# A routed expert network: one gather of two rows a token, or two gathers and an addition on GpSimd

## The chip, the cores and the metric

The kernel runs on one core of a Trainium2 chip. The metric is the device time of one execution in microseconds (us), the median of several runs. The core has TensorE (matmuls into PSUM), VectorE, ScalarE and GpSimd, SyncE that only issues DMAs, and 16 DMA engines that all queues share. GpSimd works through its instructions in order and can't reach PSUM.

## The reference, cut to what matters

`x` is 2 x 1024 tokens of 256 values. Each batch mixes eight weight matrices into one, which makes the rows that the experts see. A gate picks one of eight experts for each token, and the expert's output is added to `x`.

```python
masked_w = weight * mask[None, :, :]
w_bot = jnp.einsum('bg,got->bot', y, masked_w)
xf = (jnp.einsum('bnt,bot->bno', x, w_bot) + bias).reshape(-1, d)
top1 = jnp.argmax(xf @ gate_w.T + gate_b, axis=-1)
for e in range(n_experts):                       # 8 experts, 256 -> 1024 -> 256
    h = jax.nn.relu(xf @ w1[e].T + b1[e])
    out = out + jnp.where((top1 == e)[:, None], h @ w2[e].T + b2[e], 0)
result = x + out.reshape(b, s, d)
```

## The kernel before, in words

**Stages.** First the mixed weights are made and transposed; then TensorE computes the 16 tiles of 128 rows (`rows`, L804, copied out by ScalarE at L497) and the gate logits. SyncE stores the rows to a DRAM tensor `both_rows` of 2048 x 512 values, whose left half holds the computed rows (L339) and whose right half a copy of `x`, made by one DRAM to DRAM copy that ScalarE issues (L489). VectorE meanwhile works out the routing (L636 to L705): the tokens are sorted by expert, each expert's are padded to full tiles of 128 slots, and `tok_of_slot` says which token stands in which slot. An empty slot has a number out of bounds and is skipped by the DMAs. With these inputs there are 21 slot tiles (at least 16, at most 23); below, *slot i* is slot tile i.

**A slot.** Gather, transpose (`turn_x`, L892, 2 matmuls), high and low half of x in 16 bits (`x_hi` on ScalarE, `x_lo` on VectorE), layer 1 (48 matmuls, L909) onto a PSUM bank that ScalarE has filled with b1 (`seed_h`), `h_hi` on ScalarE and `h_lo` on VectorE, layer 2 (24 matmuls, L925) onto a bank that ScalarE has filled with b2 (`seed_y`, L527), and `y_out` on VectorE (L741), which adds the scaled result to the token's row of x in the buffer. The scatter writes that buffer to the output. Values and weights are split into a high and a low 16 bit part, so each product takes three matmuls.

**Order on each engine.** The engines run lists of their own, tied by semaphores. TensorE in slot i: `turn_x(i+1)`, `layer1(i)`, `layer2(i-1)`. VectorE in slot i: copy of the next w1 (L712), `x_lo(i+1)`, `y_out(i-2)`, splits of weights (low parts, L628), `h_lo(i)`. ScalarE in slot i: `x_hi(i+1)`, high parts of weights (L505), `seed_h(i+1)`, `h_hi(i)`, `seed_y(i)`, which waits for `y_out(i-2)` as the bank has two copies. Ahead of the first slot TensorE runs 26 matmuls on constants (L844, L886), which also mark the PSUM banks as written.

**GpSimd.** After its share of the splits it waits for the stored rows and the routing, issues `gather(0)` to `gather(3)`, and then for each i `gather(i+4)` and `scatter(i)` (L442 to L444). A gather brings 512 values a slot, both rows of a token, into one of six buffers (`RING`) of `rows_in`; from the seventh on it waits until the scatter of six slots before has landed. `scatter(i)` waits for `y_out(i)`.

**Weights.** SyncE loads chunks of 512 KB, eight at the start; after the landing of the second gather it goes on with two in flight, and puts the load of b2 (1024 KB, to all partitions) behind the first two (L354 to L366). Every chunk has its own place, so the stream waits for nobody later on.

**Loops.** The slots 0 and 1 and those from 14 on are written out, the 12 between run as a loop with as many slots in its body as there are buffers: two turns of six (`slot_tiles`, L300). From slot 16 on each piece stands under a branch on the number of slots used. GpSimd's list is written out in full.

Of the kernel before, what the change touches and what calls it, by code (L numbers as in the profile page):

```python
# [28 lines left out]
ALU = mybir.AluOpType  # L29
# [7 lines left out]
P = 128  # L37
B, S, D = 2, 1024, 256
E, H, G = 8, 1024, 8
TOK = B * S  # L40
# [19 lines left out]
RING = 6  # L60
GATHERED = 4
# [13 lines left out]
def build(nc, x_t, x_rows, cond_y, cond_w, cond_mask, cond_bias, gate_t, gate_b, w_all, b1, b2, out):  # L75
    both_rows = nc.dram_tensor("both_rows", [TOK, 2 * D], F32, kind="Internal").ap()
    with ExitStack() as ctx:
# [103 lines left out]

        rows_in = sb("rows_in", [P, RING, 2 * D])
        xg, res = rows_in[:, :, 0:D], rows_in[:, :, D:2 * D]
# [34 lines left out]
        y_seeded = sem("y_seeded")  # L218
# [22 lines left out]
        x_stored = sem("x_stored")  # L241
        stored = [sem(f"stored{n}") for n in range(RING)]
        xT_ps = sem("xT_ps")
# [71 lines left out]
        def _(sp):  # L315
# [19 lines left out]
            def store_rows(n):  # L335

                t, end = STORES[n]
                sp.wait_ge(rows_ready, end)
                sp.dma_start(both_rows[t * P:end * P, 0:D].rearrange("(t p) d -> p t d", p=P),  # L339
                             xf[:, t:end, :]).then_inc(rows_stored[n], 16)  # L340
# [32 lines left out]
        def _(pool):  # L373
# [29 lines left out]
            g.memset(rows_in[:, :, :], 0.0).then_inc(pool_step, 1)  # L403
# [18 lines left out]
            def gather(i):  # L422
                if i >= RING:
                    pool.wait_ge(stored[i % RING], 16 * (i // RING))
                g.indirect_dma_start(rows_in[:, i % RING, :], None, both_rows, token(i),  # L425
                                     bounds_check=TOK - 1, oob_is_err=False).then_inc(x_in[i % RING], 16)
# [6 lines left out]
            pool.wait_ge(pool_step, 3)  # L433
# [3 lines left out]
            pool.wait_ge(x_stored, 16)  # L437
            for i in range(GATHERED):
                gather(i)
            pool.wait_ge(experts_known, 1)  # L440
            used = load_used(pool)
            for i in range(SLOT_TILES):  # L442
                if_used(pool, used, i + GATHERED, lambda: gather(i + GATHERED))
                if_used(pool, used, i, lambda: scatter(i))  # L444
# [4 lines left out]
        def _(act):  # L449
# [22 lines left out]
            def high(n):  # L472
                act.wait_ge(landed, n + 1)
                if n >= AHEAD:
# [14 lines left out]
            act.dma_start(both_rows[:, D:2 * D].rearrange("(t p) d -> p t d", p=P),  # L489
                          x_rows.rearrange("(t p) d -> p t d", p=P)).then_inc(x_stored, 16)  # L490
# [36 lines left out]
            def seed_y(i, b, e):  # L527

                if late(i, 2):
                    act.wait_ge(y_ready, i - 1)  # L530
                a.mul(ps_y[b], b2_all[:, bass.ds(e, 1), :].rearrange("p a n -> p (a n)"),  # L531
                      WSCALE * WSCALE).then_inc(y_seeded, 1)

# [16 lines left out]
            def tile(i, b, r, turn, plan):  # L550
# [5 lines left out]
                if not late(i, 1):  # L556
                    act.wait_ge(ld_b2, 16)
                if_used(act, used, i, lambda: seed_y(i, b, plan.expert))
# [5 lines left out]
        def _(dve):  # L564
# [176 lines left out]
            def y_out(i, b, r):  # L741
                dve.wait_ge(y_ps, i + 1)
                v.scalar_tensor_tensor(res[:, r, :], ps_y[b], 1.0 / (WSCALE * WSCALE), res[:, r, :],  # L743
                                       ALU.mult, ALU.add).then_inc(y_ready, 1)
# [39 lines left out]
        def _(pe):  # L784
# [99 lines left out]
            keep_clock_up(20)  # L884
            for bank in range(1, 7):
                last = t_.matmul(psum[:, bank, :], ones_h[:, :], ones_h[:, :].unsqueeze(1).to_broadcast([P, 4, P]),  # L886
                                 start=True, stop=True)
# [27 lines left out]
            def layer2(i, b):  # L915
                e = pe.value_load(tile_expert[0:1, bass.ds(i, 1)], min_val=0, max_val=E - 1)
                pe.wait_ge(y_seeded, i + 1)
                for c in range(KH):
# [5 lines left out]
                    for hp, w in ((0, high), (1, high), (0, low)):  # L924
                        last = t_.matmul(ps_y[b], hT[:, b, hp, c * P:(c + 1) * P], w,  # L925
                                         start=False, stop=(c == KH - 1 and w is low), skip_group_check=True)
# [54 lines left out]
```

## Time and profile before

| what | us |
|---|---|
| median of 3 runs | 191.54 (191.07 to 195.81) |
| profiled execution, its own time | 195.81 |
| its span, first to last instruction | 194.1 |
| TensorE busy (L909 62.9, L925 58.5) | 158.7 |
| VectorE busy | 128.7 |
| ScalarE busy | 107.5 |
| GpSimd busy | 79.9 |

The slots begin at 56.88 and the last `y_out` ends at 186.8. The span runs from the first to the last instruction of the profiled execution; its own time adds 1.7 us around it. All rows are of this one execution, which is also the longest of the three runs. In the rows PE is TensorE, PEld its weight loads, DVE VectorE, ACT ScalarE, POOL GpSimd and SP SyncE; a q behind an engine is its instruction queue. L12 is line 12 of the kernel.

### The profile page before, as it was taken

What the parts mean: (1) busy time and instruction counts of PE and PEld (TensorE: products, weight loads), DVE (VectorE), ACT (ScalarE), POOL (GpSimd) and SP (SyncE); (2) the same over time, 40 slices, a digit from 0 to 9 for tenths busy, and PEclk for the clock granted to TensorE, in tenths of its full rate; (3) what the DMA queues carried; (4) which work ended last, traced back from release to release, by engine and by line L of the source; (5) the groups of instructions that cost most, each with busy time, mean ns of one, the idle gap of its engine ahead of it and who ended that gap; (6) DMA issues with size and microseconds to landing.
All of it is one profiled execution on the core that took longest, in us unless ns stands there. A gap on an engine that the chain in (4) does not pass through costs nothing.

```text
span 194.1 us, 6163 instructions
## 1 busy us (share of the span) xinstructions
PE 158.7 (82%) x1768; PEld 135.9 (70%) x1769; DVE 128.7 (66%) x228; ACT 107.5 (55%) x188; POOL 79.9 (41%) x72
## 2 busy tenths in 40 slices
PE   0074999928959999699989695999999999999730
PEld 0024758814449899599889585999999998988630
DVE  0499398998579889879898973768754434453200
ACT  0700775880066998488789493698643564651100
POOL 2197599901840015364336461644324444222120
PEclk9996559995887999999999997999999999999996
DMA  4999988660599568687776676002222211101000
GB/s 90 373 409 412 409 272 290 235 199 0 158 290 403 176 203 254 188 244 217 252 250 211 231 226 209 24 27 71 64 83 83 60 56 40 52 2 38 24 25 6
DMA packets 13753, 33.26 MB, mean 171 GB/s; under 512 B 2587, under 2 KB 6811, under 8 KB 13600
## 3 DMA queue, kind: packets, MB, share of 16 engines
q1 hardware_dynamic: 8272, 24.39, 36.1%
q0 software_dynamic: 2688, 6.30, 10.1%
q10 hardware_dynamic: 2768, 2.26, 3.7%
q8 instruction: 13, 0.21, 0.4%
q14 instruction: 12, 0.10, 0.2%
HBM read 30.06 MB, written 6.95 MB: 191 GB/s over the span
## 4 chain that ended last, share of the span: by engine, by line
PE 45%; DMA 31%; issue 9%; DVE 6%; SPq 2%; DVEq 2%; POOL 1%; ACT 1%; ACTq 0%; POOLq 0%
DMA wsp<-w_all 22%; PE psum L925 17%; PE psum L909 15%; PE psum L816 6%; DMA rows_in<-both_rows,tok_of_slot 4%; DVE stage L583 4%; DMA wsp<-cond_w 3%; PE psum L800 2%; PE psum L829 2%; DMA both_rows<-stage 2%; PE psum L897 1%; POOL out L430 1%; PE psum L792 1%; SPq L328 1%; DVE hT L738 1%
## 5 line engine op out<-in xcount | busy, mean ns | idle before, releaser
L909 PE MATMUL psum<-xs,stage 128*128 128x128 f16 x1008 | 62.9, 225 | 2.5 <-DVE xs L730 2.2
L909 PEld LDWEIGHTS psum<-xs,stage 128*128 128x128 f16 x1008 | 60.8, 101 | 3.7 <-issue 3.4
L925 PE MATMUL psum<-wsp,hT 128*128 x504 | 58.5, 273 | 1.6 <-issue 1.1
L430 POOL DMA_INDIRECT out<-rows_in,tok_of_slot x21 | 22.8, 1087 | 81.8 <-DVE rows_in L743 78.9
L925 PEld LDWEIGHTS psum<-wsp,hT 128*128 128x128 f16 x504 | 47.4, 98 | 8.4 <-issue 2.8
L425 POOL DMA_INDIRECT rows_in<-both_rows,tok_of_slot x21 | 30.1, 1435 | 14.6 <-issue 14.6
L738 DVE SCALAR_TENSOR_TENSOR hT<-psum,hT 128x512 f16<-128x512 f32 x42 | 27.1, 684 | 13.3 <-ACT hT L539 13.2
L628 DVE SCALAR_TENSOR_TENSOR wsp<-wsp x25 | 29.6, 1222 | 6.5 <-ACT wsp L505 6.2
L524 ACT ACTIVATE psum<-b_col 128x1024 f32 x21 | 21.4, 1019 | 18.3 <-PE psum L886 11.0
L505 ACT ACTIVATE wsp<-wsp x25 | 25.2, 1051 | 3.5 <-issue 2.3
L516 ACT ACTIVATE xs<-psum,bias_col 128x128 f16<-128x128 f32 x42 | 13.1, 362 | 22.7 <-PE psum L897 22.2
L539 ACT ACTIVATE hT<-psum 128x512 f16<-128x512 f32 x42 | 22.7, 585 | 5.0 <-PE psum L909 5.0
L730 DVE SCALAR_TENSOR_TENSOR xs<-psum,bias_col,xs 128x128 f16<-128x128 f32 x42 | 12.7, 345 | 14.1 <-ACT xs L516 13.4
L844 PE MATMUL psum<-ones_h 128*128 128x512 bf16 x30 | 9.9, 503 | 10.9 <-DMA wsp<-cond_w 10.1
L712 DVE COPY stage<-wsp 128x4096 f16 (+1 forms) x11 | 13.4, 1222 | 4.7 <-issue 4.3
L844 PEld LDWEIGHTS psum<-ones_h 128*128 128x128 bf16 x30 | 3.5, 123 | 16.1 <-issue 13.9
L897 PE MATMUL psum<-ident,rows_in 128*128 128x128 f32 x42 | 8.3, 283 | 5.9 <-DMA rows_in<-both_rows,tok_of_slot 5.9
L743 DVE SCALAR_TENSOR_TENSOR rows_in<-psum,rows_in 128x256 f32<-128x256 f32 x21 | 8.7, 416 | 6.4 <-PE psum L925 6.4
L816 PE MATMUL psum<-stage,wsp 128*128 128x256 f16 x96 | 11.6, 286 | 0.0
L816 PEld LDWEIGHTS psum<-stage,wsp 128*128 128x128 f16 x96 | 9.9, 103 | 1.5
L897 PEld LDWEIGHTS psum<-ident,rows_in 128*128 128x128 f32 x42 | 5.0, 141 | 7.6 <-DMA rows_in<-both_rows,tok_of_slot 7.0
L531 ACT ACTIVATE psum<-b_all 128x256 f32 x21 | 8.2, 389 | 1.7 <-DMA b_all<-b 1.4
(109 smaller groups left out, 119.7 us busy)
## 6 DMA issues: line engine op xcount, KB each, us to landing
wsp<-w_all SPq DMA_DIRECT2D x32, 512.0 KB
wsp<-cond_w SPq DMA_DIRECT2D x4, 512.0 KB, 6.9
wsp<-x_t SPq DMA_DIRECT2D x2, 1024.0 KB, 10.9
both_rows<-x_rows ACTq DMA_DIRECT2D x1, 2048.0 KB, 8.5
b_all<-b SPq DMA_DIRECT2D x1, 1024.0 KB, 9.7
both_rows<-stage SPq DMA_DIRECT2D x1, 768.0 KB, 3.8
both_rows<-stage SPq DMA_DIRECT2D x1, 640.0 KB, 3.3
both_rows<-stage SPq DMA_DIRECT2D x1, 384.0 KB, 3.1
```

What stands on the lines that cost most here:

```text
L425: g.indirect_dma_start(rows_in[:, i % RING, :], None, both_rows, token(i), bounds_check=TOK - 1, oob_is_err=False).then_inc(x_in[i % RING] ...
L430: g.indirect_dma_start(out, token(i), res[:, i % RING, :], None, bounds_check=TOK - 1, oob_is_err=False).then_inc(stored[i % RING], 16)
L505: a.mul(hi_of(m + EARLY), place32(m + EARLY + AHEAD), WSCALE).then_inc(hi_ready, 1)
L524: a.mul(psum[:, 1 + 2 * b:3 + 2 * b, :].rearrange("p q (c n) -> p (q c) n", n=P), b1_col[:, bass.ds(e * KH, KH)].unsqueeze(2).to_broadcast ...
L539: a.activation(hT[:, b, 0, q * HALF:(q + 1) * HALF], ps_h[b][q], ACT.Relu).then_inc(hhi_ready, 1)
L628: v.scalar_tensor_tensor(lo_of(m + EARLY), place32(m + EARLY + AHEAD), WSCALE, hi_of(m + EARLY), ALU.mult, ALU.subtract).then_inc(lo_late, 1)
L712: v.tensor_copy(w1s[:, b, :], wsp[:, bass.ds(expert * (CPE * 2 * CH), CPL * 2 * CH)]).then_inc(w1_ready, 1)
L738: v.scalar_tensor_tensor(hT[:, b, 1, q * HALF:(q + 1) * HALF], ps_h[b][q], 0.0, hT[:, b, 0, q * HALF:(q + 1) * HALF], ALU.max, ALU.subtrac ...
L816: last = t_.matmul(ps_rows[t % 4], x16[:, xp, k, t * P:(t + 1) * P], w_t[:, b, wp, k * D:(k + 1) * D], start=(k + xp + wp == 0), stop=(k = ...
L897: last = t_.transpose(ps_xT[b][:, k * P:(k + 1) * P], xg[:, r, k * P:(k + 1) * P], ident[:, :])
L909: last = t_.matmul(o, w1s[:, b, w:w + P], xs[:, b, xp, k * P:(k + 1) * P], start=False, stop=(c % 4 == 3 and k == KD - 1 and wp == 1), ski ...
L925: last = t_.matmul(ps_y[b], hT[:, b, hp, c * P:(c + 1) * P], w, start=False, stop=(c == KH - 1 and w is low), skip_group_check=True)
```

## The change

- Two gathers a slot in place of one. `gather_x` brings the computed row from a tensor of its own (`xf_rows`) into `xg`; from the fifth slot on it waits for the transpose of four slots before. `gather_res` brings the row of x from the input itself into `res`; from the fifth slot on it waits until the scatter of four slots before has landed. Each has four buffers.
- b2 is no longer put into PSUM by ScalarE. `add_b2` on GpSimd adds it to `res` once that gather has landed, and `y_out` waits for it. The first matmul of layer 2 overwrites the bank, and TensorE itself waits for `y_out` of two slots before.
- GpSimd's list is now `gather_x(i+4)`, `gather_res(i+1)`, `add_b2(i)`, `scatter(i-2)`. Ahead of it stand `gather_x(0)` to `(3)`, `gather_res(0)` and the wait for b2.
- The copy of x into `both_rows` is gone.
- The loop of slots turns three times with four slots. The 26 matmuls on constants are 22 and 4.

```diff
--- before.py
+++ after.py
@@ -57,8 +57,7 @@
 PER_TILE = 2
 
 WSCALE = 64.0
-RING = 6
-GATHERED = 4
+RING = 4
...
 def build(nc, x_t, x_rows, cond_y, cond_w, cond_mask, cond_bias, gate_t, gate_b, w_all, b1, b2, out):
-    both_rows = nc.dram_tensor("both_rows", [TOK, 2 * D], F32, kind="Internal").ap()
...
-        rows_in = sb("rows_in", [P, RING, 2 * D])
-        xg, res = rows_in[:, :, 0:D], rows_in[:, :, D:2 * D]
+        xg = sb("xg", [P, RING, D])
+        res = sb("res", [P, RING, D])
...
-        y_seeded = sem("y_seeded")
...
         x_in = [sem(f"x_in{n}") for n in range(RING)]
-        x_stored = sem("x_stored")
+        res_in = [sem(f"res_in{n}") for n in range(RING)]
         stored = [sem(f"stored{n}") for n in range(RING)]
+        res_ready = sem("res_ready")
...
                 t, end = STORES[n]
                 sp.wait_ge(rows_ready, end)
-                sp.dma_start(both_rows[t * P:end * P, 0:D].rearrange("(t p) d -> p t d", p=P),
+                sp.dma_start(xf_rows[t * P:end * P, :].rearrange("(t p) d -> p t d", p=P),
                              xf[:, t:end, :]).then_inc(rows_stored[n], 16)
...
-            g.memset(rows_in[:, :, :], 0.0).then_inc(pool_step, 1)
+            g.memset(xg[:, :, :], 0.0).then_inc(pool_step, 1)
+            g.memset(res[:, :, :], 0.0).then_inc(pool_step, 1)
...
-            def gather(i):
+            def gather_x(i):
+                if i >= RING:
+                    pool.wait_ge(xT_ps, i - RING + 1)
+                g.indirect_dma_start(xg[:, i % RING, :], None, xf_rows, token(i),
+                                     bounds_check=TOK - 1, oob_is_err=False).then_inc(x_in[i % RING], 16)
+
+            def gather_res(i):
                 if i >= RING:
                     pool.wait_ge(stored[i % RING], 16 * (i // RING))
-                g.indirect_dma_start(rows_in[:, i % RING, :], None, both_rows, token(i),
-                                     bounds_check=TOK - 1, oob_is_err=False).then_inc(x_in[i % RING], 16)
+                g.indirect_dma_start(res[:, i % RING, :], None, x_rows, token(i),
+                                     bounds_check=TOK - 1, oob_is_err=False).then_inc(res_in[i % RING], 16)
+
+            def add_b2(i):
+                e = pool.value_load(tile_expert[0:1, i:i + 1], min_val=0, max_val=E - 1)
+                pool.wait_ge(res_in[i % RING], 16 * (i // RING + 1))
+                g.tensor_tensor(res[:, i % RING, :], res[:, i % RING, :],
+                                b2_all[:, bass.ds(e, 1), :].rearrange("p a n -> p (a n)"), ALU.add).then_inc(res_ready, 1)
 
             def scatter(i):
                 pool.wait_ge(y_ready, i + 1)
                 g.indirect_dma_start(out, token(i), res[:, i % RING, :], None,
                                      bounds_check=TOK - 1, oob_is_err=False).then_inc(stored[i % RING], 16)
 
-            pool.wait_ge(pool_step, 3)
+            pool.wait_ge(pool_step, 4)
             for n in range(len(STORES)):
                 pool.wait_ge(rows_stored[n], 16)
             pool.wait_ge(routed, 1)
-            pool.wait_ge(x_stored, 16)
-            for i in range(GATHERED):
-                gather(i)
+            for i in range(RING):
+                gather_x(i)
+            gather_res(0)
+            pool.wait_ge(ld_b2, 16)
             pool.wait_ge(experts_known, 1)
             used = load_used(pool)
-            for i in range(SLOT_TILES):
-                if_used(pool, used, i + GATHERED, lambda: gather(i + GATHERED))
-                if_used(pool, used, i, lambda: scatter(i))
+            for i in range(SLOT_TILES + 2):
+                if_used(pool, used, i + RING, lambda: gather_x(i + RING))
+                if_used(pool, used, i + 1, lambda: gather_res(i + 1))
+                if_used(pool, used, i, lambda: add_b2(i))
+                if i >= 2:
+                    if_used(pool, used, i - 2, lambda: scatter(i - 2))
             for i in range(SURE - RING, SLOT_TILES):
...
-            act.dma_start(both_rows[:, D:2 * D].rearrange("(t p) d -> p t d", p=P),
-                          x_rows.rearrange("(t p) d -> p t d", p=P)).then_inc(x_stored, 16)
...
-            def seed_y(i, b, e):
-
-                if late(i, 2):
-                    act.wait_ge(y_ready, i - 1)
-                a.mul(ps_y[b], b2_all[:, bass.ds(e, 1), :].rearrange("p a n -> p (a n)"),
-                      WSCALE * WSCALE).then_inc(y_seeded, 1)
-
...
-                if not late(i, 1):
-                    act.wait_ge(ld_b2, 16)
-                if_used(act, used, i, lambda: seed_y(i, b, plan.expert))
                 return next_plan
...
             def y_out(i, b, r):
                 dve.wait_ge(y_ps, i + 1)
+                dve.wait_ge(res_ready, i + 1)
                 v.scalar_tensor_tensor(res[:, r, :], ps_y[b], 1.0 / (WSCALE * WSCALE), res[:, r, :],
                                        ALU.mult, ALU.add).then_inc(y_ready, 1)
...
             pe.wait_ge(routed, 1)
             pe.wait_ge(rows_ready, TT)
-            keep_clock_up(20)
-            for bank in range(1, 7):
-                last = t_.matmul(psum[:, bank, :], ones_h[:, :], ones_h[:, :].unsqueeze(1).to_broadcast([P, 4, P]),
+            keep_clock_up(22)
+            for q in range(4):
+                last = t_.matmul(psum[:, 1 + q, :], ones_h[:, :], ones_h[:, :].unsqueeze(1).to_broadcast([P, 4, P]),
                                  start=True, stop=True)
             last.then_inc(primed, 1)
...
             def layer2(i, b):
                 e = pe.value_load(tile_expert[0:1, bass.ds(i, 1)], min_val=0, max_val=E - 1)
-                pe.wait_ge(y_seeded, i + 1)
+                if late(i, 2):
+                    pe.wait_ge(y_ready, i - 1)
                 for c in range(KH):
...
                     for hp, w in ((0, high), (1, high), (0, low)):
                         last = t_.matmul(ps_y[b], hT[:, b, hp, c * P:(c + 1) * P], w,
-                                         start=False, stop=(c == KH - 1 and w is low), skip_group_check=True)
+                                         start=(c == 0 and w is high and hp == 0), stop=(c == KH - 1 and w is low))
                 last.then_inc(y_ps, 1)
```

## Rows read from the trace of the kernel before

**Rows 1.** Windows of the slots: length, each engine busy (x instructions), clock, DMA share, GB/s.

```profile
56.88:118.80 61.92, 55.71 (x716) 51.38 (x717) 53.77 (x77) 47.85 (x78) 22.74 (x16) 0.97 0.74 243
118.80:164.87 46.07, 45.97 (x593) 43.33 (x591) 26.05 (x47) 28.39 (x53) 18.23 (x16) 0.96 0.19 61
86.16:91.67 5.51, 5.51 (x76) 5.23 (x74) 5.51 (x9) 4.82 (x8) 1.89 (x3) 1.00 0.70 215
118.80:126.03 7.23, 7.23 (x78) 6.96 (x77) 4.56 (x7) 4.93 (x8) 2.99 (x2) 0.78 0.17 66
```

**Rows 2.** Who waited for whom: us in total, times, longest.

```profile
PE psum L897 <- DMA rows_in<-both_rows,tok_of_slot: 5.9, 4, 2.0
...
PE psum L909 <- ACT psum L524: 0.2, 1, 0.2
```

**Rows 3.** TensorE's timeline in the middle: start, us, what [idle before, released by].

```profile
80.34 0.44 PE L897 MATMUL psum<-ident,rows_in 128*128 128x128 f32 x2 [1.81 <-DMA rows_in<-both_rows,tok_of_slot]
80.61 2.84 PE L909 MATMUL psum<-xs,stage 128*128 128x128 f16 x48
...
118.44 0.57 PE L897 MATMUL psum<-ident,rows_in 128*128 128x128 f32 x2 [1.95 <-DMA rows_in<-both_rows,tok_of_slot]
```

**Rows 4.** The chain of waits ahead of the last wait: start, us, what.

```profile
109.11 1.20 POOL out L430
...
110.62 7.78 DMA rows_in<-both_rows,tok_of_slot
```

**Rows 5.** Costliest groups, from the page: busy, mean ns, idle before.

```profile
L425 POOL DMA_INDIRECT rows_in<-both_rows,tok_of_slot x21 | 30.1, 1435 | 14.6 <-issue 14.6
...
L531 ACT ACTIVATE psum<-b_all 128x256 f32 x21 | 8.2, 389 | 1.7 <-DMA b_all<-b 1.4
```

**Rows 6.** DMA issues, from the page: KB each, us to landing.

```profile
both_rows<-x_rows ACTq DMA_DIRECT2D x1, 2048.0 KB, 8.5
b_all<-b SPq DMA_DIRECT2D x1, 1024.0 KB, 9.7
```

**Rows 7.** SyncE's timeline: the load of b2.

```profile
53.51 0.43 SPq L362 DMA_DIRECT2D b_all<-b  x1
```

**Rows 8.** DMA of GpSimd's queue in 83.3:87.6, 134.0:136.3 and 136.3:138.7: packets, MB, share.

```profile
q0 software_dynamic: 48, 0.13, 7.6%
...
q0 software_dynamic: 48, 0.13, 16.2%
...
q0 software_dynamic: 80, 0.26, 35.8%
...
rows_in<-both_rows,tok_of_slot POOLq DMA_INDIRECT x1, 3.5
```

**Rows 9.** GpSimd's timeline.

```profile
10.75 3.27 POOL L385 TENSOR_TENSOR stage<-stage,hT 128x512 f32<-128x512 f32 x2
...
72.01 1.45 POOL L430 DMA_INDIRECT out<-rows_in,tok_of_slot  x1 [16.11 <-DVE rows_in L743]
...
83.33 1.02 POOL L430 DMA_INDIRECT out<-rows_in,tok_of_slot  x1 [3.76 <-DVE rows_in L743]
...
95.38 1.01 POOL L430 DMA_INDIRECT out<-rows_in,tok_of_slot  x1 [2.93 <-DMA out<-rows_in,tok_of_slot]
...
134.09 1.02 POOL L430 DMA_INDIRECT out<-rows_in,tok_of_slot  x1 [2.23 <-DVE rows_in L743]
135.41 1.03 POOL L425 DMA_INDIRECT rows_in<-both_rows,tok_of_slot  x1 [0.30 <-issue]
...
187.57 0.98 POOL L430 DMA_INDIRECT out<-rows_in,tok_of_slot  x1 [2.90 <-DVE rows_in L743]
```

**Rows 10.** VectorE's timeline: one of its y_out.

```profile
94.14 0.41 DVE L743 SCALAR_TENSOR_TENSOR rows_in<-psum,rows_in 128x256 f32<-128x256 f32 x1
```

**Rows 11.** The chain at the start: VectorE beside and behind GpSimd's additions.

```profile
11.26 1.65 DVE stage L583
...
14.60 0.76 DVE stage L583
```

More of the change, by code:

```diff
@@ L75, in build @@
 def build(nc, x_t, x_rows, cond_y, cond_w, cond_mask, cond_bias, gate_t, gate_b, w_all, b1, b2, out):
-    both_rows = nc.dram_tensor("both_rows", [TOK, 2 * D], F32, kind="Internal").ap()
+    xf_rows = nc.dram_tensor("xf_rows", [TOK, D], F32, kind="Internal").ap()
     with ExitStack() as ctx:
```

## The prediction

> **What bounds the kernel now.** I read the windows by stage, then who waited for whom, TensorE's timeline and the chain of waits, and last the timelines of GpSimd and VectorE. In the first ten slots, 56.88 to 118.80, TensorE is busy 55.71 of 61.92 us with the DMA engines at 0.74; from 118.80 to 164.87 it is busy 45.97 of 46.07 us [rows 1]. An undisturbed slot lasts 5.51 us, and in the middle VectorE is busy all of it too; once the weights are in, VectorE has room (26.05 of 46.07 us) [rows 1]. So the late part is TensorE's alone, and in the middle VectorE stands level with it. TensorE sits idle there for 5.9 us in four waits, all ahead of a transpose and all ended by the landing of a gather [rows 2]; the first (1.81 us) and the last (1.95 us) stand in its timeline [rows 3]. The chain shows why: the scatter at 109.11, right behind it the gather at 110.62, and 7.78 us until it lands [rows 4]. A gather stands behind the scatter of a finished slot, though it needs nothing of it but the buffer. The slot behind the last wait runs at a clock of 0.78 and lasts 7.23 us [rows 1].
>
> **The change, part by part.**
>
> *x gathers of their own.* `gather_x(i+4)` waits for the transpose of slot i alone and is issued behind `scatter(i-3)`, not `scatter(i-1)`: two slots, 11 us, earlier. If GpSimd keeps pace, the 5.9 us of waits go. That is the most this step gives.
>
> *ScalarE's seeds.* 21 seeds of 389 ns go, 8.2 us [rows 5]. They lie beside TensorE: in the undisturbed slot ScalarE is busy 4.82 of 5.51 us [rows 1]. Its one wait for b2 (1.4 us [rows 5]) ended long before the next slot needed it; all that TensorE waited for a ScalarE seed in the slots is 0.2 us [rows 2]. Value 0; at most 0.2 us gained, and nothing lost, as work only goes. TensorE's new wait for `y_ready(i-1)` is the one that ScalarE made for it before: 0. Behind it stand the 24 matmuls of layer 2, but VectorE issues that `y_out` ahead of the `h_lo` which the same matmuls need anyway.
>
> *The copy of x_rows* (2048 KB, 8.5 us from issue to landing [rows 6]) goes. It ran beside the row stage, far ahead of the first gather; the routing on VectorE sets when gathers start. Value 0; at most 1 us, were it to slow a weight chunk; no loss.
>
> *First gathers and the weight stream.* The first four gathers bring 1 KB rows in place of 2 KB. SyncE's stream follows the landing of the second, and its third load, that of b2, is issued at 53.51 [rows 7]; it may come up to 1 us earlier. No wait of TensorE for weights stands among its waits, so 0. The memsets shrink beside idle time: 0. The priming matmuls stay 26. The loop turns three times with 4 slots instead of twice with 6; no gap is seen at the old turn: 0, at most 0.1 us.
>
> *GpSimd's list, the part that decides.* A round was gather and scatter. Now it is `gather_x(i+4)`, `gather_res(i+1)`, `add_b2(i)`, `scatter(i-2)`. New are one DMA issue, one addition, and a closed chain: with four buffers `gather_res(i+1)` waits until `scatter(i-3)` **has landed**, which was issued just one gather before it. Behind that wait on GpSimd stand the addition, for which VectorE's `y_out` waits (and behind `y_out` the splits of weights and `h_lo`, so TensorE), the next scatter and the next x gather. Before, with six buffers, a gather waited for a scatter that was a whole slot old.
>
> One round of that chain is: a scatter's start to its landing, waking, issue of gather_res, gap, addition, gap.
> - Landing. Middle: the 48 packets of the scatter issued at 83.33 lie in the window that ends at 87.6, 4.3 us on; late: those of 134.09 in the one that ends at 136.3, 2.2 us [rows 8, 9]. A gather's 80 packets lie before 138.7, and it lands 3.5 us behind its issue at 135.41, at 138.9 [rows 8, 9]; so I add 0.4: 4.7 and 2.6. Bounds: 4.3 and 2.2 below; above, the gather's 7.78 in the middle [rows 4] and 3.5 late.
> - Waking: 0.83 us, from the end of `y_out` (94.14 + 0.41) to the scatter at 95.38 [rows 9, 10].
> - Issue of gather_res: 1.44 us in the middle, the mean of all [rows 5]; 1.03 late [rows 9]. Gap: 0.3, from the scatter's end to 135.41 [rows 9].
> - Addition of 128x256: no row. Two of 128x512 take 3.27 us, 1.64 each [rows 9]: 0.82 if by size, 1.64 if all of it were fixed. I take 0.86, near the first.
> - The two engines hold each other up: a gather's issue is 1.44 in the mean against 1.03 late, without VectorE's splits. For what is left of it, 0.3 a late round (0 to 0.4).
>
> Middle: 4.7 + 0.83 + 1.44 + 0.3 + 0.86 + 0.3 = 8.4, say 8.5. Late: 2.6 + 0.83 + 1.03 + 0.3 + 0.86 + 0.3 + 0.3 = 6.2. Both are longer than 5.51: GpSimd becomes the bound, by 3.0 and 0.7 us a slot.
>
> A page of the Trainium skill bears on the landing: "DMA: Bandwidth & Descriptors", the section on the anatomy of one SWDGE DMA, gives a fixed 2.0 us plus the bytes over 436 GB/s, most of it the receipt of the write; for 128 KB that is an estimate of 2.3 us. By it all twelve late rounds would be 0.3 shorter and the sum 3.6 us less. The late packets agree with it; those of the middle, up to 4.3 us, don't.
>
> **The sum**, against the profiled execution. b2 is issued at 53.51 [rows 7] and takes 9.7 us [rows 6]; GpSimd now waits for it ahead of its loop and is awake at 63.2 + 0.8 = 64.0. Three rounds without a wait for a scatter take 2 x 1.44 + 0.86 + 3 x 0.3 = 4.64 each: `scatter(0)` at 77.9 (before: 72.01 [rows 9]). The wait for b2 is itself covered, as the third addition is done by 77.6 and `scatter(2)`, which follows `y_out(2)`, came at 83.33 [rows 9]; but GpSimd has no lead left. The weights end soon after 118.8 (DMA share 0.17 from there [rows 1]); so five rounds at 8.5: `scatter(5)` at 120.4. Twelve at 6.2: `scatter(17)` at 194.8. Behind it no gather_res is left: the 18th comes 2.8 later (its rows have still to land, 3.5 us behind an issue that came 2.5 before `scatter(17)`, then waking and addition), the other two 1.4 each: `scatter(20)` at 200.4. It was at 187.57 [rows 9]: +12.8 us, and 195.81 + 12.8 = 208.6 for this execution. That execution was 4.3 us above the median of the runs shown (195.81 to 191.54), hence **204.3 us**. TensorE's old waits lie inside the longer rounds and give nothing back.
>
> **Rivals.**
> - *TensorE's clock* falls in the idle 3 us of each slot and stays low. For: the slot of 7.23 us behind 1.95 us idle. Against: the first wait of 1.81 us was followed by matmuls at full pace (2.84 us for the 48 in a slot), and 7.2 us is hidden in a round of 8.5. If late slots took 7.2 instead of 6.2: 204.3 + 12 = 216.
> - *Only the middle is bound.* Late rounds at TensorE's 5.5, as GpSimd's issues alone are 1.02 + 2 x 1.03 + 0.86 + 4 x 0.3 = 5.1, if the landing takes 2.2 and nothing holds GpSimd up: 204.3 - 12 x 0.7 = 196.
> - *VectorE held up by the addition.* GpSimd keeps pace, but each addition stops VectorE for 0.86 us: the same VectorE operation took 1.65 us beside GpSimd's additions and 0.76 without them [rows 11]. Ten slots of the middle, where VectorE has no room, cost 8.6, less the 5.9 gained: 194. "SBUF — State Buffer" of the Trainium skill, section "Who interferes with whom", has it that a VectorE instruction with two SBUF inputs contends with a GpSimd one that reads SBUF; rows 11 agree.
> - *GpSimd keeps pace* (the other side). Each scatter lands within the issue of the x gather behind it, so no round exceeds 5.5 and the waits go: 191.54 - 5.9 = 185.6. It decides from a landing of 1.7 us in the middle (4.7 less the 3.0 by which the round is too long); packets that lie up to 4.3 us behind the issue are against it.
>
> **Chances.** Forecast 0.60, clock 0.15, only the middle 0.10, VectorE 0.07, the other side 0.08. With the unknown terms at their low bounds (rounds of 7.3 and 5.5) the time is about 190, with the high ones over 220. I leave out the other side and the worst: 193 to 218. Within 2% (187.7 to 195.4), about what a measurement of this kernel can tell from no change, lie VectorE's case and the low edge of the forecast and of the middle's case: 0.12. Faster by more: 0.08. Slower by more: 0.80.
>
> **What would show it.** Right: in GpSimd's timeline each gather_res from slot 4 on has an idle time ahead of it that ends with the landing of a scatter; 8 to 9 us between scatters in the middle, near 6.2 late; the first at about 78; `y_out` waits for GpSimd's addition, and TensorE no longer for gathers but for VectorE; additions near 0.86 us. Wrong: intervals of 5.5 us with no wait ahead of gather_res; a first scatter far from 78; a clock near 0.8 for many slots; additions over 1.5 us.

## The result, and the profile after

The changed kernel takes 199.9 us (median of 4 runs, 197.25 to 200.75), the kernel before 191.36 beside it (191.07 to 195.81). The ratio is 1.036, with a 95% interval of 1.026 to 1.047: slower. Medians, here and below, are of all runs, ratios of the fast ones alone, which lie within 1.5% of their kernel's fastest. The profiled execution took 199.18 us, with a span of 197.5.

First who waited for whom in the kernel after: us in total, times, longest. These answer to [rows 2].

```profile
POOL res L431 <- DMA out<-res,tok_of_slot: 26.5, 12, 3.9
DVE res L748 <- POOL res L437: 24.6, 16, 3.2
...
PE psum L931 <- DVE hT L742: 6.0, 4, 2.7
```

GpSimd waits ahead of `gather_res` for the landing of a scatter, VectorE's `y_out` waits for the addition, and TensorE's layer 2 waits for the `h_lo` that VectorE issues behind that `y_out`. TensorE's four waits for a gather have shrunk to one of 0.20 us. So the 5.9 us did go, and 6.0 us of another wait stand in their place.

The costliest groups of the page (busy, mean ns, idle before), beside those of [rows 5] and with `b_all` as in [rows 6]:

```profile
L431 POOL DMA_INDIRECT res<-x_rows,tok_of_slot x21 | 25.5, 1213 | 29.9 <-DMA out<-res,tok_of_slot 26.5
L425 POOL DMA_INDIRECT xg<-xf_rows,tok_of_slot x21 | 29.9, 1426 | 20.9 <-issue 12.1
...
L632 DVE SCALAR_TENSOR_TENSOR wsp<-wsp x25 | 31.3, 1289 | 4.2 <-issue 4.2
...
L442 POOL DMA_INDIRECT out<-res,tok_of_slot x21 | 23.2, 1104 | 3.8 <-issue 3.5
...
L437 POOL TENSOR_TENSOR res<-res,b_all 128x256 f32<-128x256 f32 x21 | 17.3, 822 | 0.5
...
b_all<-b SPq DMA_DIRECT2D x1, 1024.0 KB, 8.2
```

GpSimd's timeline, to be read against [rows 9]:

```profile
76.33 1.83 POOL L442 DMA_INDIRECT out<-res,tok_of_slot  x1 [0.17 <-issue]
78.47 1.04 POOL L425 DMA_INDIRECT xg<-xf_rows,tok_of_slot  x1 [0.30 <-issue]
82.87 1.84 POOL L431 DMA_INDIRECT res<-x_rows,tok_of_slot  x1 [3.36 <-DMA out<-res,tok_of_slot]
84.74 0.74 POOL L437 TENSOR_TENSOR res<-res,b_all 128x256 f32<-128x256 f32 x1
85.65 1.83 POOL L442 DMA_INDIRECT out<-res,tok_of_slot  x1 [0.17 <-issue]
...
117.96 1.03 POOL L442 DMA_INDIRECT out<-res,tok_of_slot  x1 [0.17 <-issue]
...
123.59 1.03 POOL L442 DMA_INDIRECT out<-res,tok_of_slot  x1 [0.17 <-issue]
124.93 1.72 POOL L425 DMA_INDIRECT xg<-xf_rows,tok_of_slot  x1 [0.30 <-issue]
126.95 0.99 POOL L431 DMA_INDIRECT res<-x_rows,tok_of_slot  x1 [0.31 <-issue]
...
140.00 1.03 POOL L442 DMA_INDIRECT out<-res,tok_of_slot  x1 [0.17 <-issue]
141.34 1.04 POOL L425 DMA_INDIRECT xg<-xf_rows,tok_of_slot  x1 [0.30 <-issue]
143.27 1.96 POOL L431 DMA_INDIRECT res<-x_rows,tok_of_slot  x1 [0.89 <-DMA out<-res,tok_of_slot]
...
189.19 0.99 POOL L442 DMA_INDIRECT out<-res,tok_of_slot  x1 [0.30 <-DMA out<-res,tok_of_slot]
```

One round can be read off: scatter, x gather, 3.36 us idle until the scatter has landed, `gather_res`, addition, next scatter. The chain of waits has the landings themselves (start, us, what; between the last two shown it has none):

```profile
76.33 5.75 DMA out<-res,tok_of_slot
...
85.65 4.79 DMA out<-res,tok_of_slot
...
93.82 5.01 DMA out<-res,tok_of_slot
...
101.55 4.68 DMA out<-res,tok_of_slot
...
109.33 5.92 DMA out<-res,tok_of_slot
...
140.00 2.47 DMA out<-res,tok_of_slot
```

Beside the stream of weights a scatter of 128 KB lands 4.7 to 5.9 us (mean 5.23) after its start, and about 2.47 us once the weights are in (2.46 to 2.48 in five of the seven that the chain has after 118; the other two took 3.06 and 4.14). A middle round is 5.23 + 0.80 (waking) + 1.38 (mean issue of the five `gather_res`) + 0.02 + 0.74 + 0.17 = 8.3 us, and from 76.33 to 117.96 five of them take 41.6 us. A late one is 2.47 + 0.80 + 1.00 + 0.02 + 0.74 + 0.17 = 5.2 us, less than TensorE's 5.5. Yet the twelve late rounds, from 117.96 to 184.57, take 66.6 us, or 5.55 each, and it is still GpSimd's own list that makes them: no scatter of the 21 waits for a `y_out` (3.8 us of idle time ahead of all of them, in gaps of 0.17 to 0.35), where in the kernel before they waited 78.9 us for VectorE. Some late rounds are longer than 5.2 because their issues are (an x gather of 1.7 us, as at 124.93, a `gather_res` of 1.96) or because the landing is.

The chain of work that ended last, from the pages of the two profiles, says the same: by engine and by line after, by line before.

```profile
DMA 33%; issue 23%; POOL 14%; DVE 10%; PE 8%; POOLq 5%; SPq 1%; DVEq 0%
DMA out<-res,tok_of_slot 23%; POOL xg L425 5%; DMA b_all<-b 4%; POOL res L437 4%; DVE stage L587 4%; DMA wsp<-cond_w 3%; POOLq L435 3%; POOL out L442 3%; POOL res L431 2%; PE psum L805 2%; PE psum L834 2%; DMA xg<-xf_rows,tok_of_slot 1%; DMA res<-x_rows,tok_of_slot 1%; PE psum L883 1%; PE psum L821 1%
```

```profile
DMA wsp<-w_all 22%; PE psum L925 17%; PE psum L909 15%; PE psum L816 6%; DMA rows_in<-both_rows,tok_of_slot 4%; DVE stage L583 4%; DMA wsp<-cond_w 3%; PE psum L800 2%; PE psum L829 2%; DMA both_rows<-stage 2%; PE psum L897 1%; POOL out L430 1%; PE psum L792 1%; SPq L328 1%; DVE hT L738 1%
```

The two layers, L925 and L909 before, are 32% of that chain; after, L931 and L914 don't stand in it.

TensorE at the end of one middle round, and VectorE at the end of the next:

```profile
106.72 4.16 PE L931 MATMUL psum<-wsp,hT 128*128 x24 [2.66 <-DVE hT L742]
```

```profile
117.90 0.42 DVE L748 SCALAR_TENSOR_TENSOR res<-psum,res 128x256 f32<-128x256 f32 x1 [3.23 <-POOL res L437]
```

The windows of the middle and the late part (columns as in [rows 1]), from first slot to last transpose:

```profile
56.87:124.59 67.72, 62.46 (x789) 57.40 (x789) 56.89 (x81) 49.84 (x75) 42.60 (x34) 0.95 0.69 224
124.59:169.78 45.19, 44.93 (x594) 41.90 (x593) 26.60 (x48) 24.41 (x44) 34.04 (x33) 1.00 0.19 58
```

In the late part TensorE is busy 44.93 of 45.19 us: it keeps its old pace there, and GpSimd's rounds of 5.55 us run beside its slots of 5.5.

### The profile page after: what moved, and what is told of

It reads as the page before. It is cut to its first block, busy times and chain, and to the rows that moved or that the text cites. A ratio compares the mean times of both kernels' runs of the same rounds, so it can differ in the third digit from the quotient of the medians.

```text
span 197.5 us, 6297 instructions
## 1 busy us (share of the span) xinstructions
PE 159.0 (81%) x1768; PEld 135.2 (68%) x1769; DVE 131.1 (66%) x228; ACT 102.1 (52%) x167; POOL 121.5 (62%) x115
## 4 chain that ended last, share of the span: by engine, by line
DMA 33%; issue 23%; POOL 14%; DVE 10%; PE 8%; POOLq 5%; SPq 1%; DVEq 0%
DMA out<-res,tok_of_slot 23%; POOL xg L425 5%; DMA b_all<-b 4%; POOL res L437 4%; DVE stage L587 4%; DMA wsp<-cond_w 3%; POOLq L435 3%; POOL out L442 3%; POOL res L431 2%; PE psum L805 2%; PE psum L834 2%; DMA xg<-xf_rows,tok_of_slot 1%; DMA res<-x_rows,tok_of_slot 1%; PE psum L883 1%; PE psum L821 1%
## 5 line engine op out<-in xcount | busy, mean ns | idle before, releaser
L931 PE MATMUL psum<-wsp,hT 128*128 x504 | 59.9, 277 | 6.5 <-DVE hT L742 6.0
L914 PE MATMUL psum<-xs,stage 128*128 128x128 f16 x1008 | 61.4, 222 | 2.2 <-DVE xs L734 2.2
L914 PEld LDWEIGHTS psum<-xs,stage 128*128 128x128 f16 x1008 | 59.4, 99 | 3.4 <-issue 3.0
L931 PEld LDWEIGHTS psum<-wsp,hT 128*128 128x128 f16 x504 | 48.1, 99 | 14.4 <-issue 8.1
L431 POOL DMA_INDIRECT res<-x_rows,tok_of_slot x21 | 25.5, 1213 | 29.9 <-DMA out<-res,tok_of_slot 26.5
L425 POOL DMA_INDIRECT xg<-xf_rows,tok_of_slot x21 | 29.9, 1426 | 20.9 <-issue 12.1
L632 DVE SCALAR_TENSOR_TENSOR wsp<-wsp x25 | 31.3, 1289 | 4.2 <-issue 4.2
L442 POOL DMA_INDIRECT out<-res,tok_of_slot x21 | 23.2, 1104 | 3.8 <-issue 3.5
L748 DVE SCALAR_TENSOR_TENSOR res<-psum,res 128x256 f32<-128x256 f32 x21 | 8.8, 421 | 24.6 <-POOL res L437 24.6
L849 PE MATMUL psum<-ones_h 128*128 128x512 bf16 x32 | 10.8, 509 | 11.0 <-DMA wsp<-cond_w 10.3
L437 POOL TENSOR_TENSOR res<-res,b_all 128x256 f32<-128x256 f32 x21 | 17.3, 822 | 0.5
L409 POOL TENSOR_TENSOR wsp<-wsp 128x1024 f16<-128x1024 f32 x3 | 7.3, 2452 | 5.2 <-ACT wsp L482 5.2
```

The lines of the kernel that those rows point to most:

```text
L425: g.indirect_dma_start(xg[:, i % RING, :], None, xf_rows, token(i), bounds_check=TOK - 1, oob_is_err=False).then_inc(x_in[i % RING], 16)
L431: g.indirect_dma_start(res[:, i % RING, :], None, x_rows, token(i), bounds_check=TOK - 1, oob_is_err=False).then_inc(res_in[i % RING], 16)
L437: g.tensor_tensor(res[:, i % RING, :], res[:, i % RING, :], b2_all[:, bass.ds(e, 1), :].rearrange("p a n -> p (a n)"), ALU.add).then_inc(r ...
L442: g.indirect_dma_start(out, token(i), res[:, i % RING, :], None, bounds_check=TOK - 1, oob_is_err=False).then_inc(stored[i % RING], 16)
L632: v.scalar_tensor_tensor(lo_of(m + EARLY), place32(m + EARLY + AHEAD), WSCALE, hi_of(m + EARLY), ALU.mult, ALU.subtract).then_inc(lo_late, 1)
L914: last = t_.matmul(o, w1s[:, b, w:w + P], xs[:, b, xp, k * P:(k + 1) * P], start=False, stop=(c % 4 == 3 and k == KD - 1 and wp == 1), ski ...
```

## The experiments

The kernel before ran beside every experiment, with medians of 191.8 to 192.5 us; ratios are to that, and times are medians. "Five" is the time from the first scatter to the sixth, the chain's own stretch with the weight stream: 41.6 us after, 29.8 before (28.6 in its second trace). Theory A is the prediction's closed chain: the landing of a scatter stands inside GpSimd's list.

**The kernel before once more.** No edit.

> The kernel before, unchanged, for a second trace of it: its profiled execution of 195.81 us was 4.3 us above the median of its runs. Both theories expect a ratio of 1.00 and a time of 191 to 192 us. Open is which stretch of the slots the 4.3 us came from. If they came from the slot with the clock at 0.78 and the wait ahead of it, this trace has no such slot, shorter waits for gathers (under 5.9 us in sum) and a last y_out near 182 us instead of 186.4.

192.52 us, 1.0005 (0.996 to 1.005); its profiled execution took 191.94 us, 3.9 less than the one in the rows. Who waited for whom, and the windows:

```profile
PE psum L897 <- DMA rows_in<-both_rows,tok_of_slot: 2.4, 4, 1.3
```

```profile
57.20:121.59 64.39, 60.98 (x788) 56.46 (x789) 57.33 (x84) 52.57 (x87) 24.86 (x18) 0.97 0.73 243
121.59:166.56 44.97, 44.65 (x594) 41.93 (x593) 25.36 (x48) 26.49 (x52) 16.98 (x16) 1.00 0.19 59
```

So more than half of the 5.9 us of waits [rows 2] (3.5 us) belonged to that one execution. Against this trace, whose span is 190.1, the change costs 197.5 - 190.1 = 7.4 us: the last transpose of those windows comes 3.2 us later (169.78 to 166.56), the last scatter a further 2.4 (189.19 to 183.58, 5.6 in all), and the end of the span lies 8.3 us behind that scatter's start where it was 6.5: 1.8 more.

**Six buffers.** What closes the chain is the wait for a scatter issued one gather earlier; with six buffers it is two slots older.

```diff
-RING = 4
+RING = 6
```

> The changed kernel with six buffers of each kind instead of four, so that a gather of residual rows waits for a scatter issued five rounds of GpSimd's list before it and not two DMA issues before it. Theory A (the landing of the scatter inside GpSimd's list is what the middle waits for): no gather_res waits for a landing; GpSimd's round in the middle is its work alone, 1.03 + 0.3 + 1.7 + 0.3 + 1.4 + 0.74 + 0.17 = 5.6 us instead of 8.3, so the middle runs at TensorE's pace and the time falls to 186 to 191 us, at or under the kernel before. Theory B (GpSimd's additional work, one more issue and the addition, or VectorE being held up by it, is the cost): the list is as long as before and the time stays at 197 us or more.

196.77 us, 1.013 (1.002 to 1.024). The waits for a landing are gone, and GpSimd's timeline in the middle has none:

```profile
98.59 1.02 POOL L442 DMA_INDIRECT out<-res,tok_of_slot  x1 [0.17 <-issue]
99.91 1.70 POOL L425 DMA_INDIRECT xg<-xf_rows,tok_of_slot  x1 [0.31 <-issue]
101.92 1.94 POOL L431 DMA_INDIRECT res<-x_rows,tok_of_slot  x1 [0.30 <-issue]
103.88 0.74 POOL L437 TENSOR_TENSOR res<-res,b_all 128x256 f32<-128x256 f32 x1
104.78 1.44 POOL L442 DMA_INDIRECT out<-res,tok_of_slot  x1 [0.17 <-issue]
```

Five takes 32.0 us, and TensorE's layers are back in the chain that ended last (L914 30% and L931 30% on the page). So theory A was right on the waits but not on the time (186 to 191 us), which came out just under what the other theory gave (197 or more, were the additional work itself the cost). One late slot, between the transposes at 141.34 and 154.00, lasts 12.7 us in place of 5.5. TensorE's timeline there:

```profile
144.70 0.44 PE L914 MATMUL psum<-xs,stage 128*128 128x128 f16 x5 [0.45 <-issue]
145.48 0.38 PE L914 MATMUL psum<-xs,stage 128*128 128x128 f16 x4 [0.34 <-issue]
...
147.00 1.21 PE L914 MATMUL psum<-xs,stage 128*128 128x128 f16 x7 [0.45 <-issue]
...
149.71 4.46 PE L931 MATMUL psum<-wsp,hT 128*128 x24
```

Nothing is waited for ("issue"): a few matmuls come every 0.75 us. The windows 143.50 to 149.60 and 149.60 to 154.00 show the granted clock at 0.73 and 0.60. I call this a *burst slot*. This trace is of the longest of the four executions (198.52 us; the shortest took 193.99), so the others may have had less of it.

**No addition.** ScalarE seeds the bank with b2 again, and `y_out` waits for the gather itself; two gathers and four buffers stay.

```diff
-                if_used(pool, used, i, lambda: add_b2(i))
...
-                dve.wait_ge(res_ready, i + 1)
+                dve.wait_ge(res_in[r], 16 * turn)
...
-                if late(i, 2):
-                    pe.wait_ge(y_ready, i - 1)
+                pe.wait_ge(y_seeded, i + 1)
```

> The changed kernel with b2 put into PSUM by ScalarE again and no addition on GpSimd; two gathers, four buffers, and y_out waits for the landing of the residual row itself. Theory A (landing of the scatter in the list): the closed chain stays, shorter by the addition and its gap, 0.9 us a round; five rounds of the middle give 4.5 us back, a little less as GpSimd also no longer waits for b2 at the start: 194 to 196 us. Theory B (the addition is the cost, by itself or by holding VectorE up): all 8 us come back, 189 to 192 us.

204.01 us (200.34 to 207.74, too wide for a ratio), slower still: missed, by both theories. The landings are waited for as before (26.3 us, 12 times) and five takes 40.1, 0.3 less a round, in place of 0.9. The rest is a burst slot of 16.2 us where 5.5 is usual (119.34 to 135.54), and 9.6 us behind the last scatter.

**b2 ahead of the weight stream**, so that GpSimd's loop starts earlier.

```diff
+            sp.dma_start(b2_all[:, :, :], b2.partition_broadcast(P)).then_inc(ld_b2, 16)
...
-            sp.dma_start(b2_all[:, :, :], b2.partition_broadcast(P)).then_inc(ld_b2, 16)
```

> The changed kernel with the load of b2 issued right behind the last confirmed chunk, ahead of the wait for the second gather, so that GpSimd no longer waits for it ahead of its list. Theory A: GpSimd's first scatter comes at 71 to 72 us instead of 76.3, that lead is used up by rounds of 8.3 us, and the time falls by 3 to 5 us, to 195 to 197. Theory C (the first wait is covered, as my prediction had it, and the late rounds catch up what the middle loses): no change, 199 to 200.

198.55 us, 1.034 (1.026 to 1.043). GpSimd's timeline shows why the gain didn't come:

```profile
71.45 1.53 POOL L442 DMA_INDIRECT out<-res,tok_of_slot  x1 [2.49 <-DVE res L748]
73.28 1.04 POOL L425 DMA_INDIRECT xg<-xf_rows,tok_of_slot  x1 [0.30 <-issue]
79.79 2.06 POOL L431 DMA_INDIRECT res<-x_rows,tok_of_slot  x1 [5.47 <-DMA out<-res,tok_of_slot]
```

The time lies between the two ranges expected. The first scatter starts 4.9 us earlier, and then its landing takes 5.5 us of waiting: the next scatter is at 83.76, 1.9 us ahead of after's 85.65. Five is 42.9.

**Six buffers and no addition.** The edits of the two experiments of these names together.

> Two gathers, six buffers, b2 put into PSUM by ScalarE, no addition: what is left of the change is the early x gather and the second issue. Theory A (landing of the scatter inside GpSimd's list): no wait for a landing ahead of gather_res, GpSimd's round about 4.7 us, TensorE never waits for a gather: 186 to 190 us, faster than the kernel before, unless TensorE's instructions come slowly in a slot, as they did in one slot of e1_ring6 and e2_no_addition (theory D, 7 to 11 us): then 194 to 200 with such a slot in the trace.

200.27 us, 1.040 (1.026 to 1.054): worse than six buffers alone. No landing is waited for; three slots last 8.3, 10.8 and 7.5 us, with matmuls in bursts.

**Empty instructions** ahead of TensorE's slots, once with six buffers, once with four and without the addition, to see whether the bursts hang on where TensorE's code lies.

```diff
+            for _ in range(64):
+                pe.nop()
```

> e1_ring6 with 64 empty instructions on TensorE ahead of its slots, and nothing else. In e1_ring6 TensorE's 48 matmuls of one slot (141.5 to 149.6) came in bursts of 2 to 17 every 0.75 us while nothing held them, and the slot took 12.7 us instead of 5.5. Theory D (that slot belongs to the place of the code in TensorE's instruction stream): the burst slot moves to another slot or goes; if it goes, the median falls from 196.8 to 188 to 191. Theory E (a chance event of one execution): it may be there or not at any place, and the median stays within 1.5 us of 196.8.

195.06 us (10 runs), 1.009 (1.003 to 1.016). The bursts are shorter (slots of 8.5 and 6.8 us) and at the same place, 141 to 156.

> e2_no_addition with the same 64 empty instructions on TensorE. Its trace has such a burst slot at 119.5 to 129.9, 16.2 us instead of 5.5, and its four times were 200.3 to 207.7. Theory D: it moves or goes, and if it goes the time is what theory A expected of e2_no_addition, 194 to 196. Theory E: the median stays above 200.

202.12 us, 1.061 (1.049 to 1.074). A burst slot of 12.2 us, again the same slot as without the empty instructions (the one behind the transpose at 119.34 there and at 120.44 here). So moving the code by 64 instructions does not move the burst slot, and it isn't one execution's chance.

**A second addition** of the same size into a buffer that nobody reads, once with six buffers and once with four.

```diff
+            def add_again(i):
+                if i > 0:
+                    pool.wait_ge(again, i)
+                g.tensor_tensor(junk[:, :], b2_all[:, 0, :], b2_all[:, 1, :], ALU.add).then_inc(again, 1)
...
-                if_used(pool, used, i, lambda: add_b2(i))
+                if_used(pool, used, i, lambda: (add_b2(i), add_again(i)))
```

> e1_ring6 with a second addition of 128x256 on GpSimd in each round, into a buffer that nobody reads. Theory A: GpSimd's round grows by 0.74 + 0.17 = 0.9 us, from 5.2 to 6.4 in the middle to 6.2 to 7.3, which is over TensorE's 5.5 in ten slots: 5 to 9 us more than e1_ring6, with y_out waiting for the addition. Theory B' (with six buffers GpSimd's list is covered, and only what VectorE loses beside the addition counts): ten slots by 0.4 us at most, as VectorE's splits took 2.9 to 3.1 us beside an addition and 2.35 without: up to 4 us more, and y_out doesn't wait.

197.43 us, 1.031 (1.021 to 1.041); the medians differ by 0.7 us from six buffers alone, the ratios by 0.018, or 3.4 us. `y_out` waits 2.7 us for an addition in all, against 0.9, and the first scatter comes 1.9 us later.

> The changed kernel (four buffers) with the same second addition of 128x256 in each round as in e7_ring6_two_additions, where it cost under 3 us. Theory A: here it lies on the closed chain, so rounds of the middle grow from 8.3 by 0.9 us to 9.2 (five of them, 4.5 us) and late ones from 5.3 to 6.2, over TensorE's 5.5 (twelve by 0.6, 7 us): 207 to 212 us. Theory B' (the addition costs by holding VectorE up, with four buffers as with six): 201 to 204 us.

209.68 us, 1.096 (1.084 to 1.108): 9.8 us by the medians above after, 11 by the ratios, for the same 21 additions. GpSimd's timeline in the middle:

```profile
88.93 1.03 POOL L449 DMA_INDIRECT out<-res,tok_of_slot  x1 [0.17 <-issue]
...
94.15 1.27 POOL L433 DMA_INDIRECT res<-x_rows,tok_of_slot  x1 [2.85 <-DMA out<-res,tok_of_slot]
95.44 0.74 POOL L439 TENSOR_TENSOR res<-res,b_all 128x256 f32<-128x256 f32 x1
96.12 0.74 POOL L445 TENSOR_TENSOR junk<-b_all 128x256 f32<-128x256 f32 x1
```

The first scatter comes 3.1 us later (79.41), five is 41.8, only 0.2 more, since the five landings were 0.7 us shorter (mean 4.49, as the chain has them), the twelve late rounds take 71.2 in place of 66.6 (+4.6), and the last three 5.6 in place of 4.6. No scatter waits for a `y_out` here either. The late rounds that took 5.2 us take 5.9 now, 0.7 more; the first four, which had x gathers of 1.7 us, have them at 1.04 and hardly grow (22.0 us before, 22.5 now). Why the landings in the middle were shorter, I can't say.

**The kernel before with five gathers ahead.** This closes the same chain in the kernel before, with nothing else of the change: the gather then waits for the scatter issued just before it.

```diff
-GATHERED = 4
+GATHERED = 5
```

> The kernel before with one number changed: GpSimd gathers five slots ahead instead of four, with its six buffers. gather(i+5) then waits for the landing of scatter(i-1), which is issued right ahead of it: the closed chain of the changed kernel, with no second gather and no addition. Theory A: a round in the middle is 5.0 (landing) + 0.8 + 1.4 + 0.3 = 7.5 us, with a wait for a landing ahead of each gather; its gathers stand one slot earlier, so TensorE may be fed for some slots, then it isn't: five rounds cost up to 5 x 2 = 10 us, less the 3 us that TensorE now waits for gathers: 194 to 200 us. Rival F (a lead of one slot more is worth more than the chain costs): 188 to 191, TensorE without waits for gathers.

199.18 us, 1.037 (1.026 to 1.049), as slow as the change. Who waited for whom, and GpSimd's timeline:

```profile
POOL rows_in L425 <- DMA out<-rows_in,tok_of_slot: 42.0, 13, 6.5
...
PE psum L897 <- DMA rows_in<-both_rows,tok_of_slot: 7.4, 3, 4.6
```

```profile
78.07 1.03 POOL L425 DMA_INDIRECT rows_in<-both_rows,tok_of_slot  x1 [5.28 <-DMA out<-rows_in,tok_of_slot]
79.41 1.62 POOL L430 DMA_INDIRECT out<-rows_in,tok_of_slot  x1 [0.31 <-issue]
85.25 1.26 POOL L425 DMA_INDIRECT rows_in<-both_rows,tok_of_slot  x1 [4.23 <-DMA out<-rows_in,tok_of_slot]
```

Five is 38.5 against 29.8, with no addition, no second gather and ScalarE's seeds in place.

**The kernel after once more.** No edit.

> The changed kernel, unchanged, beside the others of this call. 197 to 201 us. With theory A: five scatters 7.5 to 9.5 us apart in the middle, each gather_res there behind the landing of a scatter; the late ones 5.2 to 6 us apart. No slot in which TensorE's instructions come in bursts, as in the first trace (theory D), or one, if such slots come by chance (theory E); then the time is longer by it.

199.1 us, 1.039 (1.028 to 1.051). Five 40.2, GpSimd 26.6 us behind landings, `y_out` 24.2 us behind additions: the waits of after repeat within 0.4 us. Its twelve late rounds take 69.0 us, 5.75 each, over TensorE's 5.5, again with no scatter that waits for a `y_out`.

**Six buffers and b2 early.** Both edits together.

> The changed kernel with six buffers and with b2 loaded ahead of the wait for the second gather (e3_b2_early gave 1.4 us with four buffers). Theory A: no closed chain and GpSimd's list starts 5 us earlier, so its rounds of 6.5 to 7 us in the middle are covered by that lead: no y_out waits for an addition, TensorE waits for no gather: 187 to 190 us if no slot comes in bursts, 190 to 196 if one does.

197.72 us, 1.033 (1.023 to 1.042): missed. Neither landings of scatters nor additions are waited for, and the two slots between 117.6 and 131.8 last 7.0 and 7.2 us and one from 143.4 on 7.7, with bursts. No version tried is faster than the kernel before.

## Why the prediction was right in sign and too high in size

*The mechanism is shown from three sides.* Taking away the chain's closing wait (six buffers, which also give x gathers more lead and the loop six slots) brings five from 41.6 to 32.0 us, TensorE back into the chain that ended last, and the time from 199.9 to 196.8, or 195.1 with the empty instructions; adding the same wait to the kernel before costs 3.7% (there it reaches TensorE by late gathers, 7.4 us of waits); and the same additions cost 10 to 11 us where the chain is closed (3.1 of them ahead of the first scatter) and 0.7 to 3.4 where it is open. The waits stand where the prediction put them: the landing ahead of `gather_res`, the addition ahead of `y_out`, VectorE ahead of TensorE.

*x gathers of their own.* TensorE's waits for gathers went (0.20 us left). That the gain of this stays inside the longer rounds was right.

*ScalarE's seeds, the copy, the first gathers: 0.* Ahead of its layers TensorE waited for no weights before or after, and for a seed 0.2 us before. The copy and the first gathers were not taken apart, so their 0 is only consistent with this. Removing the addition and bringing the seeds back did not give what A said (204.0 and 200.3), and the bursts that ate it are not explained: the addition's own price is known only from doubling it, and how the change's loss divides between the closed chain and GpSimd's additional work stays open.

*The first scatter.* 76.33, not 77.9: b2 was issued 0.4 us earlier and took 8.2 us, not the 9.7 of before.

*The middle rounds.* 8.3 us, not 8.5. The landing was 5.23 in the mean, above my 4.7, and the addition 0.74, the gaps 0.02 and 0.17, below mine. Of the two prices for the addition, the one by size (0.82) was right; two early ones took 1.72 and 1.55, which makes the mean 0.82. That the sum fits so well is in part luck: the landing's 0.5 us too little and the 0.5 too much for gaps and addition cancel.

*The late rounds: the step that failed.* I had 6.2 us, from a landing of 2.6, waking, an issue of 1.03, an addition of 0.86, two gaps of 0.3 and 0.3 of hold-up. Measured are mostly 2.47 for the landing, 1.00, 0.74, and 0.02 and 0.17 for the gaps, which makes 5.2; the twelve rounds took 66.6 us, not 74.4: 7.8 of the 9.4 us between 208.6 and 199.18. What stands above 12 x 5.2, 0.35 us a round, is GpSimd's own (longer issues and landings), near the 0.3 I had for hold-up, and not TensorE's pace, for which no scatter waited. So GpSimd stayed the bound in the late part as forecast, by 0.05 us a slot and not 0.7, and what was mis-sized are the two gaps (0.4 us together), the addition and the landing (0.1 each). And only 12 of the 17 `gather_res` from slot 4 on show a wait that the profile ends with a landing; I had expected all. The last three rounds took 4.6, not 5.6. In the other direction, 8.3 us lie behind the last scatter and not 6.5.

"DMA: Bandwidth & Descriptors" of the Trainium skill, the section on the anatomy of one SWDGE DMA, gives an estimate of 2.3 us for this landing; the late landings of 2.47 are near it, those of 4.7 to 5.9 beside the stream of weights are not. Reckoned with it, the late round would have come out at 5.9, nearer to the 5.55 measured.

*The base.* I took 4.3 us off because the profiled execution was that much above the median. That was wrong: those 4.3 us were waits and a low clock of TensorE, which the second trace of before lacks, while my sum ran along GpSimd's chain in absolute time and held none of them. It should have been compared with 199.18 and left at 208.6; the wrong subtraction halved the miss, 204.3 against 199.9, and that was luck.

*The rivals.* "Only the middle is bound" (196, or 200.2 without the wrong subtraction) was nearest: it had late rounds of 5.5. Its reason, TensorE's pace, is not what made them, but the two are only 0.05 us apart. "Clock stays low" fell: the late window is at 1.00. "VectorE held up": its splits take 1289 ns against 1222, 25 x 67 ns = 1.7 us, not the 8.6 of that rival, and with six buffers, where they take 1295, the middle is no longer bound. "SBUF — State Buffer" of the Trainium skill, section "Who interferes with whom", names this contention; here it is real and small. "GpSimd keeps pace" fell with the landing: it needed 1.7 us and got 5.2.

*Why the scatters come 15 us late and the end only 5.6.* Scatter 17 starts at 184.6, against 169.4 in the second trace of before. But in GpSimd's list `scatter(17)` stands behind `add_b2(19)`, so `y_out(18)` has ended by then and `y_out(19)` is running, and the last three scatters follow within 4.6 us in place of 14.2, which returns 9.6.

## What to carry to other kernels

Where an engine issues a scatter and later waits for a buffer that this scatter frees, count how many instructions stand between the two in its in-order list: a landing of 2.5 us, 5 under load, was hidden with a slot or more of distance, and with one gather of distance all of it was paid that the two issues didn't cover. Ask at the result which engine's list the chain of work runs through, stage by stage: a busy TensorE (44.93 of 45.19 us) didn't mean that the others waited for it. Terms of some tenths decide when two engines are within 10% of each other: read the gap behind each kind of instruction for itself (0.3 us behind a DMA issue, 0.02 and 0.17 around an addition). And take off the base only what the chain reckoned contains.

## What the hardware showed that was not expected

- *Burst slots.* In one to three slots of the kernels with six buffers or without the addition, TensorE gets 1 to 7 matmuls every 0.75 us and stands idle 0.25 to 0.5 us between, waiting for nothing the profile shows; a slot grows from 5.5 to 7 to 16 us, and the granted clock falls to 0.73 and 0.60. The place is the same with and without 64 empty instructions, in both pairs. Before, after and their repeats have at most 1.9 us of such idle time ahead of their layers, b2 early 5.0 and the second addition on four buffers 3.5; six buffers with the empty instructions have 3.3, so the line between kernels with and without bursts is not sharp. The cause is open.
- *The end.* 6.5 us lie between the last scatter's start and the end of the span in the three traces of kernels built like before, 8.2 to 8.3 in after and all kernels with six buffers, 8.9 with b2 early, and 9.6 and 9.8 with four buffers and no addition. It is 1.8 of the 7.4 us that the change costs, and with the bursts it is why six buffers alone still lose 1%. Its cause is open too.
